# Moving two sums of roots from GpSimd to VectorE, and splitting the operand batches and the last row copy

## What was changed

It has three parts. All six sums of a step are VectorE's: one of chunk 1 comes ahead of `square` of chunk 2, and that of chunk 5 ahead of the last `score_of`. GpSimd makes the operands by score kind, in instructions of half the size, each kind with its own semaphore for the transpose, and at other places of its list; its small copies `factors`, `vectors` and `values` come at the end of the step. The row copy of chunk 5 is the last thing of its own batch's step on ScalarE; before, it came after the first two roots of the next step.

```diff
-    ZV = 4
-    ZP = NC_ - ZV
+    ZV = NC_
...
-                sp.wait_ge(tok_ok, b + 1)
+                sp.wait_ge(tokh_ok if kind == HYP else toke_ok, b + 1)
...
-            def operand(n):
+            def operand(n, kind):
 
                 t, side = divmod(n, 2)
-                given = vec[:, t, 2 * side:2 * side + 2, :, :].unsqueeze(3).broadcast_to([P, 2, H, 2, D])
-                both = stk[:, :, side, t, :, :, :]
-                return both[:, :, :, slots[side][0], :], both[:, :, :, slots[side][1], :], given
-
-            def upper(b):
+                given = vec[:, t, 2 * side + kind, :, :].unsqueeze(2).broadcast_to([P, H, 2, D])
+                both = stk[:, kind, side, t, :, :, :]
+                return both[:, :, slots[side][0], :], both[:, :, slots[side][1], :], given
+
+            def upper(b, kind):
...
-            def add_roots(s, par, c):
-                pool.wait_ge(s_ok, s * NC_ + c + 1)
-                nc.gpsimd.tensor_tensor(za[:, par, c, :], za[:, par, c, :], zb[:, c, :], ALU.add).then_inc(zp_ok, 1)
...
                 if build:
                     pool.wait_ge(x_ok, b * NC_ + 1)
-                    upper(s + 1)
-                    pool.wait_ge(x_ok, b * NC_ + 2)
-                    lower(s + 1, 0, 3)
+                    upper(s + 1, HYP)
+                    lower(s + 1, HYP, 0, 2)
                 split_max(b, bpar, 0)
+                split_max(b, bpar, 1)
                 if build:
-                    pool.wait_ge(z_ok, s * ZV + 1)
-                    lower(s + 1, 3, 4)
-                split_max(b, bpar, 1)
+                    pool.wait_ge(z_ok, s * ZV + 3)
+                    lower(s + 1, HYP, 2, 4)
+                split_max(b, bpar, 2)
+                if build:
+                    pool.wait_ge(z_ok, s * ZV + 4)
+                    upper(s + 1, EUC)
+                split_max(b, bpar, 3)
+                if build:
+                    pool.wait_ge(z_ok, s * ZV + 5)
+                    lower(s + 1, EUC, 0, 2)
+                split_max(b, bpar, 4)
+                if build:
+                    pool.wait_ge(z_ok, s * ZV + 6)
+                    lower(s + 1, EUC, 2, 4)
+                split_max(b, bpar, 5)
                 if work:
-                    add_roots(s, par, 4)
-                split_max(b, bpar, 2)
+                    factors(s, par, False)
+                if s + 2 < NB:
+                    vectors(s + 2)
                 if work:
-                    add_roots(s, par, 5)
-                split_max(b, bpar, 3)
-                if work:
-                    pool.wait_ge(z_ok, (s + 1) * ZV)
                     values(s, par, False)
-                split_max(b, bpar, 4)
-                if s + 2 < NB:
-                    pool.wait_ge(x_ok, (b + 1) * NC_)
-                    vectors(s + 2)
-                split_max(b, bpar, 5)
...
                         nc.scalar.activation(zb[:, c, :], zb[:, c, :], ACT.Sqrt, bias=1.0,
                                              scale=0.5 / (HS * HS)).then_inc(s_ok, 1)
-                        if has_two and c == 0:
-                            evac_max(s - 2, 5)
...
                     if has_prev and c < 5:
                         exps(s - 1, c)
+                if has_prev:
+                    evac_max(s - 1, 5)
...
                     top(0)
                     add_roots(s, par, 0)
                     top(1)
+                    add_roots(s, par, 1)
                     square(b, bpar, 2)
-                    add_roots(s, par, 1)
+                    add_roots(s, par, 2)
                     top(2)
                     square(b, bpar, 3)
-                    add_roots(s, par, 2)
+                    add_roots(s, par, 3)
                     top(3)
                     square(b, bpar, 4)
-                    add_roots(s, par, 3)
+                    add_roots(s, par, 4)
                     top(4)
                     square(b, bpar, 5)
+                    add_roots(s, par, 5)
                     if has_two:
                         normalise(s - 2)
                     top(5)
```

More of the change, by code:

```diff
@@ L271, in sandwich @@
         tok_step = sem("tok_step")
-        tok_ok = sem("tok_ok")
+        tokh_ok = sem("tokh_ok")
+        toke_ok = sem("toke_ok")
         v_ok = sem("v_ok")
@@ L279, in sandwich @@
         z_ok = sem("z_ok")
-        zp_ok = sem("zp_ok")
         l_ok = sem("l_ok")
@@ L483, in _ @@
             pool.wait_ge(fac_ok, 1)
-            TS = 13
+            TS = 20
             slots = {0: (slice(0, 2), slice(2, 4)), 1: (slice(0, 4, 2), slice(1, 4, 2))}
@@ L507, in vectors, with lower @@
                     nc.gpsimd.tensor_copy(vec[:, :, 1 + 2 * qk, :, 0], tmt[:, rows, qk, :]).then_inc(tok_step, 1)
-            def operand(n):
+            def operand(n, kind):
                 t, side = divmod(n, 2)
-                given = vec[:, t, 2 * side:2 * side + 2, :, :].unsqueeze(3).broadcast_to([P, 2, H, 2, D])
-                both = stk[:, :, side, t, :, :, :]
-                return both[:, :, :, slots[side][0], :], both[:, :, :, slots[side][1], :], given
-            def upper(b):
+                given = vec[:, t, 2 * side + kind, :, :].unsqueeze(2).broadcast_to([P, H, 2, D])
+                both = stk[:, kind, side, t, :, :, :]
+                return both[:, :, slots[side][0], :], both[:, :, slots[side][1], :], given
+            def upper(b, kind):
                 pool.wait_ge(tok_step, b * TS + 6)
-                reuse(pool, opd_ok, b * 32)
+                if b > 0:
+                    pool.wait_ge(opd_ok, b * 32 - 16 * (kind == HYP))
                 for n in range(4):
-                    high, low, given = operand(n)
+                    high, low, given = operand(n, kind)
                     nc.gpsimd.tensor_scalar(high, given, 1.0, 0.0, ALU.mult, ALU.add).then_inc(tok_step, 1)
-                pool.wait_ge(tok_step, b * TS + 10)
-            def lower(b, first, end):
+                pool.wait_ge(tok_step, b * TS + (10 if kind == HYP else 17))
+            def lower(b, kind, first, end):
                 for n in range(first, end):
-                    high, low, given = operand(n)
+                    high, low, given = operand(n, kind)
                     last = nc.gpsimd.tensor_tensor(low, given, high, ALU.subtract)
-                    last.then_inc(tok_ok if n == 3 else tok_step, 1)
+                    last.then_inc(tok_step if n < 3 else tokh_ok if kind == HYP else toke_ok, 1)
                 if end == 4:
-                    pool.wait_ge(tok_step, b * TS + 13)
-                    pool.wait_ge(tok_ok, b + 1)
+                    pool.wait_ge(tok_step, b * TS + (13 if kind == HYP else 20))
+                    pool.wait_ge(tokh_ok if kind == HYP else toke_ok, b + 1)
             def factors(b, par, first):
@@ L575, in split_max @@
                 nc.gpsimd.tensor_copy(term[2], rest[1]).then_inc(mt_ok, 1)
-            def add_roots(s, par, c):
-                pool.wait_ge(s_ok, s * NC_ + c + 1)
-                nc.gpsimd.tensor_tensor(za[:, par, c, :], za[:, par, c, :], zb[:, c, :], ALU.add).then_inc(zp_ok, 1)
             def step(s, par, has_prev=True, has_two=True, work=True, build=True):
                 b, bpar = s - 1, 1 - par
-                if work:
-                    factors(s, par, not has_prev)
                 if not has_prev:
-                    add_roots(s, par, 4)
-                    add_roots(s, par, 5)
+                    factors(s, par, True)
                     values(s, par, True)
@@ L594, in step @@
                     pool.wait_ge(x_ok, b * NC_ + 1)
-                    upper(s + 1)
-                    pool.wait_ge(x_ok, b * NC_ + 2)
-                    lower(s + 1, 0, 3)
+                    upper(s + 1, HYP)
+                    lower(s + 1, HYP, 0, 2)
                 split_max(b, bpar, 0)
+                split_max(b, bpar, 1)
                 if build:
-                    pool.wait_ge(z_ok, s * ZV + 1)
-                    lower(s + 1, 3, 4)
-                split_max(b, bpar, 1)
+                    pool.wait_ge(z_ok, s * ZV + 3)
[13 more added lines that the diff above has]
+                split_max(b, bpar, 5)
                 if work:
-                    add_roots(s, par, 4)
-                split_max(b, bpar, 2)
+                    factors(s, par, False)
+                if s + 2 < NB:
+                    vectors(s + 2)
                 if work:
-                    add_roots(s, par, 5)
-                split_max(b, bpar, 3)
-                if work:
-                    pool.wait_ge(z_ok, (s + 1) * ZV)
                     values(s, par, False)
-                split_max(b, bpar, 4)
-                if s + 2 < NB:
-                    pool.wait_ge(x_ok, (b + 1) * NC_)
-                    vectors(s + 2)
-                split_max(b, bpar, 5)
             for b in range(2):
                 vectors(b)
-                upper(b)
-                lower(b, 0, 4)
+                upper(b, HYP)
+                lower(b, HYP, 0, 4)
```

(6 more changed lines are left out.)

## The computation

```python
scores_euclid = jnp.einsum('bhtd,bhsd->bhts', q, k) / math.sqrt(D)
...
inner = -jnp.einsum('bhti,bhsi->bhts', q_hyp[..., :1], k_hyp[..., :1]) + jnp.einsum('bhtd,bhsd->bhts', q_hyp[..., 1:], k_hyp[..., 1:])
mdot = jnp.maximum(-inner, 1.0 + 1e-06)
dist = jnp.arccosh(mdot)
scores_hyper = -(dist * dist) / curv_k
scores = (1.0 - alpha) * scores_euclid + alpha * scores_hyper
scores = jnp.where(causal[None, None], scores, -jnp.inf)
attn = jax.nn.softmax(scores, axis=-1) * spike_mask
y = jnp.einsum('bhts,bhsd->bhtd', attn, v)
```

## Baseline

| what | value |
|---|---|
| time, median of 3 runs | 1024.85 us (1023.62 to 1025.74) |
| the profiled execution's own time / its span | 1018.6 us / 1016.9 us |
| TensorE / weight load busy | 65% / 52% |
| VectorE busy | 75% |
| ScalarE busy | 58% |
| GpSimd busy | 56% |
| VectorE sum of roots (L1489), 64 of 128x1024 | 1215 ns each |
| GpSimd sum of roots (L579), 32 of 128x1024 | 2357 ns each |
| VectorE `floor` (L1449), 96 of them | idle before: 52.6 us in all, ended by TensorE's score |
| GpSimd operands, 128x512: `upper` (L522) / `lower` (L529) | 622 / 1162 ns each, 64 of either |
| ScalarE root (L1187, L1190) / logarithm (L1153), 128x1024 | 1048, 1057 / 1062 ns each |

### One profiled run, no edit

How to read it: one execution, slowest core, us unless ns; L and a number is a source line. 1 busy time by engine, 2 the same in 40 slices (tenths; PEclk the granted TensorE clock), 3 DMA queues, 4 the chain that set the end, 5 groups by cost and what they waited for, 6 DMA issues and landing times.

```text
span 1016.9 us, 16527 instructions
## 1 busy us (share of the span) xinstructions
PE 657.7 (65%) x5210; PEld 532.3 (52%) x5210; DVE 766.8 (75%) x2356; ACT 588.4 (58%) x868; POOL 573.6 (56%) x969
## 2 busy tenths in 40 slices
PE   2650267787797787877877977979953503956750
PEld 1320045565675665655656756757852502856650
DVE  5798897988988988988988989889647500656561
ACT  3441878668678677687687687685343100443441
POOL 2240475675765765756756656625245177577753
PEclk9785568998888888888988889899985555978885
DMA  8130010210211311211211111113000026434310
GB/s 267 45 69 14 0 35 10 42 27 16 44 21 22 44 21 23 42 22 23 42 22 22 33 21 32 22 22 108 2 1 0 12 107 224 124 124 141 105 37 12
DMA packets 88069, 50.78 MB, mean 50 GB/s; under 512 B 69403, under 2 KB 82078, under 8 KB 87984
## 3 DMA queue, kind: packets, MB, share of 16 engines
q1 hardware_dynamic: 81968, 32.82, 14.7%
q0 software_dynamic: 6016, 16.92, 4.9%
HBM read 21.12 MB, written 12.35 MB: 33 GB/s over the span
## 4 chain that ended last, share of the span: by engine, by line
PE 30%; POOL 21%; DVE 16%; issue 16%; DMA 1%; ACT 1%; POOLq 0%; ACTq 0%; DVEq 0%
PE yps L851 12%; PE tra L829 6%; DVE za L1482 5%; PE tra L824 4%; POOL mrest L572 4%; PE score L770 3%; POOL out_x L684 3%; POOL rows_d L670 3%; POOL za L579 2%; DVE zb L1449 2%; POOL zb L690 2%; POOL mterm L575 2%; DVE za L1489 2%; DVE za L1471 1%; POOL var L690 1%
## 5 line engine op out<-in xcount | busy, mean ns | idle before, releaser
L1471 DVE SCALAR_TENSOR_TENSOR za<-za,acb 128x256 f32<-128x256 f32 (+1 forms) x512 | 221.9, 498 | 2.9 <-ACT za L1153 2.9
L1482 DVE CUSTOM_DVE_ANT_0 za<-score,za 128x256 f32<-128x256 f32 (+1 forms) x512 | 149.2, 351 | 10.0 <-issue 8.5
L1449 DVE TENSOR_SCALAR zb<-score 128x1024 f32<-128x1024 f32 x96 | 114.0, 1219 | 52.6 <-PE score L770 52.6
L829 PE MATMUL tra<-ident,za 128*128 128x128 f32 x768 | 140.3, 314 | 0.0
L824 PE MATMUL tra<-mrow,pick 128*128 128x256 bf16 (+1 forms) x512 | 85.1, 276 | 71.5 <-issue 49.2
L851 PE MATMUL yps<-pt,vone 128*72 128x128 f32 x1024 | 124.6, 275 | 0.0
L770 PE MATMUL score<-opd 32*128 32x256 f16 (+1 forms) x1024 | 74.9, 256 | 69.3 <-DVE zb L1449 62.5
L851 PEld LDWEIGHTS yps<-pt,vone 128*72 128x72 f32 x1024 | 112.2, 143 | 7.7 <-issue 3.0
L829 PEld LDWEIGHTS tra<-ident,za 128*128 128x128 f32 x768 | 106.5, 164 | 3.0
L1187 ACT ACTIVATE za<-zb 128x1024 f32<-128x1024 f32 x96 | 100.6, 1048 | 10.1 <-DVE zb L1449 9.1
L1190 ACT ACTIVATE zb<-zb 128x1024 f32<-128x1024 f32 x96 | 101.5, 1057 | 3.0
(11 more groups left out here) (218 smaller groups left out, 1417.6 us busy)
## 6 DMA issues: line engine op xcount, KB each, us to landing
rows_d<-za SPq DMA_DIRECT2D x1, 5280.0 KB, 21.3
za<-rows_d SPq DMA_DIRECT2D x10, 528.0 KB, 3.8
za<-in_w,zb POOLq DMA_INDIRECT x40, 3.8
out_x<-zb,za POOLq DMA_INDIRECT x40, 2.3
xin<-in_x SPq DMA_DIRECT2D x1, 512.0 KB, 4.8
opd<-stk SPq DMA_TRANSPOSE x32, 4.3
rows_d<-big,zb POOLq DMA_INDIRECT x32, 2.4
big<-in_wo SPq DMA_DIRECT2D x1, 256.0 KB
```

Of the source, the lines that this page charges most:

```text
L829: last = nc.tensor.matmul(tra[j][:, n * P:(n + 1) * P], za[:, par, c, j * 512 + n * P:j * 512 + (n + 1) * P], ident[:, :], start=False, st ...
L1449: V.tensor_scalar(zb[:, c, :], bank2[:, :], M_MIN * HS * HS, -HS * HS, ALU.max, ALU.add).then_inc(w_ok, 1)
L1471: last = V.scalar_tensor_tensor(v, v, acb[:, par, tt * H + h:tt * H + h + 1], v, ALU.mult, ALU.mult)
L1482: last = V.tensor_tensor_reduce(out=v, in0=bank2[:, col:col + width], in1=v, scale=1.0, scalar=-3.0e38, op0=ALU.add, op1=ALU.max, accum_ou ...
```

## Forecast, written ahead of the run

VectorE, busy 34.73 of 38.62 us, was taken to pace each step. +2.4 - 2.1 - 0.6 + 0.8 - 2.3 + 1.0 = -0.8, taken as -1.3 us, gave -18 us over 14 steps: 1007 us, range 995 to 1023.

## On the chip

Run time went down by 5.1%.

The kernel after takes 972.15 us (median, 970.93 to 973.49) beside 1024.42 us for the kernel before in the same comparison: a ratio of 0.9489, 95% interval 0.9472 to 0.9505. Timed again with the last of the experiments the same two kernels stand at 974.41 and 1018.43 us, 0.9562 (0.9536 to 0.9587).

A forecast was written before the change was run, and what follows sets the result against it.

The forecast's parts named there:

- That VectorE waits for the copy: ScalarE's row copy, behind two roots, delays TensorE's last `turn` and VectorE's product; moved from 436.63 to near 433.3, no wait.
- The size of that wait: VectorE's idle time for the product queued behind TensorE's last `turn`: 2.29 us, booked as -2.3 us a step.
- The new wait of 1.0 us: ScalarE's exponentials behind its roots gate the product of VectorE's third `score_of`: about +1 us a step.
- VectorE's work: VectorE's busy time in an attention step, 34.73 us before, stays near 35.2 us with two more sums.
- two sums: Two more sums of 1.2 us each on VectorE: +2.4 us a step.
- squares freed: VectorE's squares without GpSimd sums beside them: -2.1 us a step, and -0.6 for the one beside the old fourth `lower`.
- small copies beside the first square: GpSimd's `vectors` and `values` now run beside VectorE's first square: charged +0.8 us a step.
- The way to a slower time: GpSimd's pieces and splits queue behind VectorE's sums, maxima reach TensorE later: +0.6 us a step, 1033 us; slower: chance 0.10.

The follow-up runs named there:

- the last of the experiments: Kernel after, copy alone, and copy with sums with `values` waiting for four sums, timed together: 974.41, 975.60 and 975.18 us beside 1018.43 us for the kernel before.

## Afterwards

### Why the gain was foreseen and its size was not

The main cause of the outcome is the place of the row copy in ScalarE's list: a copy of 0.27 us that hands the row maxima of a batch's last chunk to TensorE's `turn`, which adds them to the scores. With that copy alone moved the kernel took 975.6 us beside 1018.4 us (0.958), and the whole change took 974.4 us beside the same 1018.4 us (0.956). With the whole change but that copy at its old place it took 1008.3 us beside 1017.4 us (0.9895): the two other parts, which gain nothing beside the moved copy, gain some 1% while the copy is at its old place.

**That VectorE waits for the copy: right.** The prediction said that VectorE sets the pace of a step, and that the copy, made two roots after it could be, held TensorE's last `turn` and so the product of VectorE's fifth `floor` (the instruction that takes the fifth of six products out of PSUM), and that at the end of its own batch it would run some 3 us earlier and end that wait. In the kernel after, the wait is gone, VectorE is busy for 99% of a step, and the copy costs ScalarE only its own 0.3 us ahead of the table load. The Trainium skill, page "PSUM — Partial Sum Buffer", section "Engine vs sequencer instructions", says that the queue of ScalarE is strict FIFO; the trace of the kernel before agrees, as the copy ran at 436.63 us, behind the table load and both roots, though TensorE's turned maximum (L809) was written at about 432:

```profile
431.75 0.22 PE L809 MATMUL yps<-identb,mterm 128*12 128x128 bf16 x1
...
433.17 1.28 ACT L1187 ACT_TABLE_LOAD   x1
434.46 1.06 ACT L1187 ACTIVATE za<-zb 128x1024 f32<-128x1024 f32 x1
435.55 1.06 ACT L1190 ACTIVATE zb<-zb 128x1024 f32<-128x1024 f32 x1
```

In the place of the table load, at 433.17, the copy would have run 3.5 us earlier, and TensorE's idle time for it is 3.5 us.

**The size of that wait: wrong, and it is the first of two terms that failed.** The prediction took 2.29 us a step from one row, which is the shortest of them all. The 14 waits ahead of the fifth `floor` in the trace before are 2.3 to 3.7 us long, 2.95 us in the mean, the second `floor` waited another 0.8 us a step, and the first `score_of` (VectorE's sum of the two kinds of scores) 0.56 us. In all 4.31 us of a step were idle; 0.36 us were left after. The profile's own sum, 52.6 us ahead of 96 `floor`s, already stood against 14 x 2.29 = 32 us. The prediction also set the gain against a step of 38.62 us, one of the shorter ones; their mean is 39.17 us.

Part of that wait was TensorE's clock. TensorE's timeline before, in the step after the one that the prediction read:

```profile
475.93 0.59 PE L824 MATMUL tra<-mrow,pick 128*128 128x256 bf16 x2 [3.52 <-issue]
476.31 1.06 PE L829 MATMUL tra<-ident,za 128*128 128x128 f32 x4
...
478.44 2.96 PE L851 MATMUL yps<-xin,vone 128*72 128x128 f32 x16
481.34 0.41 PE L770 MATMUL score<-opd 32*128 32x256 f16 x8
```

and busy times, the granted clock third from the end. Before, in that step:

```profile
476.00:479.00 3.00, 3.00 (x15) 2.81 (x16) 2.49 (x9) 2.94 (x4) 0.87 (x2) 0.50 0.00 0
...
479.00:480.30 1.30, 1.30 (x8) 1.30 (x7) 0.00 (x0) 1.30 (x2) 1.30 (x2) 0.50 0.06 13
```

Before, in the step that the prediction read (TensorE alone):

```profile
437.00:439.50 2.50, 2.50 (x12) 0.50 0.00 0
439.50:441.50 2.00, 2.00 (x22) 0.97 0.00 0
```

After:

```profile
410.78:414.00 3.22, 3.22 (x30) 3.02 (x32) 3.22 (x10) 3.18 (x3) 2.20 (x8) 1.00 0.00 0
```

TensorE stood idle for 3.52 us for the copy, and was then granted 0.50 of its clock (1.2 of 2.4 GHz). From the `turn` to the product it took 5.41 us (475.93 to 481.34) there, 4.42 us in the step before it, and 3.15 us (410.78 to 413.93) in the step shown of the kernel after, at the full clock and with no idle time ahead. Over all 14 steps before it took 4.4 to 5.8 us, at a mean clock of 0.53 to 0.70; with the copy alone moved it took 3.15 us in each of the 14, at 1.00. So 1.3 to 2.7 us of each step's delay came not from the copy's lateness itself but from the slow clock behind the idle time, and went with it. It is also what spreads VectorE's wait: TensorE's idle time is 3.5 us in each of the 14 steps, and the waits of 2.3 to 2.4 us are in the steps where the stretch behind it took 4.4 to 4.5 us. The name "issue" at that 3.52 us hides the releaser: the `turn` starts 0.1 us behind the copy's end (0.27 us from 436.63 on, `turn` at 437.00) in all 14 steps.

**The new wait of 1.0 us: wrong, the second term that failed.** The prediction said that ScalarE's exponentials behind the roots gate the product of the third `score_of`. They gate the fifth's: TensorE's list has the `attend` that uses them (the product of the weights with the values) ahead of `prod(10)`, and position 10 of the twelve, counted from 0, is the Euclidean product of chunk 4. The kernel after shows the distance, on TensorE and VectorE:

```profile
428.54 1.97 PE L850 MATMUL yps<-xin,vone 128*72 128x128 f32 x16
430.44 0.39 PE L769 MATMUL score<-opd 32*128 32x256 f16 x4
...
436.56 0.41 DVE L1474 CUSTOM_DVE_ANT_0 za<-score,za 128x256 f32<-128x256 f32 x1
```

The product begins at 430.44 and ends with its mask at about 431.2, and the fifth `score_of` begins at 436.56: over five us to spare where a wait was booked. Of all VectorE's idle time only 0.36 us a step were left.

**VectorE's work: the right sign and close.** Booked were +2.4 us for two sums, -2.7 us for squares freed, +0.8 us for small copies beside the first square, +0.5 us net; measured +0.87 us. In the mean of the steps the squares of chunks 2, 3 and 4 went from 2.26, 2.83 and 2.76 us to 1.67, 1.67 and 1.83 us, near what was booked, and that of chunk 0 from 2.18 to 2.97 us, the 0.8 us booked. What was not booked is 0.3 us more for the square of chunk 1 (2.25 to 2.56 us) and 0.2 us each that the squares of chunks 4 and 5 take above the free 1.66 us, beside the operands' pieces. The overlap itself is plain in the trace before: a GpSimd sum from 414.49 to 416.84 us ran beside a square that began at 415.42, and the square took 1.24 us more than the free one, nearly the 1.42 us that they shared. The first of its four parts took all of it, 1.72 us where the others took 0.47:

```profile
415.42 1.72 DVE L1471 SCALAR_TENSOR_TENSOR za<-za,acb 128x256 f32<-128x256 f32 x1
```

The Trainium skill, page "SBUF — State Buffer", section "SBUF: two separate sides", calls the port pair of these two engines an exclusive lock for a whole instruction. By that rule the square would start in earnest at 416.84 and end 1.66 us later, at 418.50; it ended at 418.32, so the trace agrees to 0.2 us.

**The balance of the sum.** Booked: +2.4 - 2.7 + 0.8 - 2.3 + 1.0 = -0.8 us a step, taken as -1.3. Measured: +0.87 us of work and -3.95 us of waits, where -2.3 + 1.0 = -1.3 us had been booked for the waits; in all -3.08 us a step, 40 us in 13 steps, and some 7 us more ahead of them and behind them, the first of the full steps among them.

**The way to a slower time was real, and the change steps round it.** The prediction's rival had maxima reaching TensorE late behind the longer run of sums. With all sums on VectorE and GpSimd's old list the kernel took 1041.9 us beside 1017.4 us, and with the copy moved as well 991.6 us: GpSimd's `values`, a small copy, waited for the last of VectorE's sums, by then the sixth, and held back the split of the row maxima of chunk 4 by about 3 us. With that wait set to the fourth sum the second of these kernels took 975.2 us beside 1018.4 us. The new order of GpSimd's list, with `values` at the end of the step, takes the same wait out of that place. So what lets the sums move without a loss is where `values` stands; the operands in pieces of half the size were not needed for it, and neither part is a gain on top of the copy.

**Open.** The whole change, the copy alone moved, and the copy moved with the sums and that wait at the fourth all have steps of 36.12 to 36.16 us, though VectorE's work in them differs by 0.95 us (34.87 to 35.82) and its idle time makes up the rest. After the whole change VectorE's own list fills the step to 99%. What sets the same length in the other two, where VectorE waits some 1.2 us for the second product, was not tested. The trace of the third gives a hint: followed back from 477 to 440 us, its chain of work goes through TensorE's `turn`s and `attend`s and through ScalarE's table load, six pairs of roots and the next table load (446.80 to 461.71), and holds nothing of VectorE. By this reading ScalarE and TensorE, and not VectorE, set the step there.

### What to carry to other kernels

A tiny hand-over (0.27 us here) that another engine waits for belongs ahead of the long instructions of the engine that makes it: its price is the queue ahead of it, plus what its consumer then loses in clock. Take the size of a wait from its sum over all steps and not from one row, and ask whether the consumer also runs slower after it. When work moves from one engine to another, look at every wait that counts the moved instructions: a count that meant the fourth of four means another moment when it becomes the sixth of six.

### What the runs showed of the hardware

An idle time of 3.5 us on TensorE was followed by 0.50 of its clock for the next 2.5 us in one step and for at least 4.3 us in another, so the same idle time cost from 1.3 to 2.7 us behind it over the 14 steps; with the idle time gone, the same stretch ran at 1.00 and the 13 steps at 0.96 in the mean instead of 0.88. GpSimd's low operand pieces of half the size took 683 ns in place of 1162 ns, so two of them cost 204 ns more than one of the full size. A square of four parts that began while GpSimd was adding two tiles lost all of its 1.24 us in the first part, and the other three ran at their usual 0.47 us.
